# Cross-attention: other row order for the stacked keys and queries, and the maxima's rows in two DMAs

### What is the reference?

```python
# B=2, S=512 queries, 1024 context tokens, HIDDEN=1024, 32 heads of 32; all float32
mu = mean(x); var = mean((x - mu)**2)
xn = (x - mu) * rsqrt(var + 1e-5) * gamma + beta
Q = split_heads(xn @ Wq.T)
K = V = split_heads(ctx)
scores = einsum('bhsd,bhtd->bhst', Q, K) * 32 ** -0.5
scores = where(mask, scores, -inf)
attn = einsum('bhst,bhtd->bhsd', softmax(scores), V)
out = x + merge_heads(attn) @ Wout.T
```

### What does the change do?

A head's 96 stacked rows keep their three products but come in another order. The keys' high part goes to rows 0 to 63, each row twice, by one DMA with a repeated source, and the low part to rows 64 to 95. The queries' two parts lie side by side in one tile `QT` and go to rows 0 to 63 in one DMA, high and low by turns; the high part goes to rows 64 to 95. A step's stacking is 16 DMAs in place of 24, issued all keys first, then all queries, in place of head by head. The bias rows of four heads go in two DMAs (4 partitions to one row each) in place of eight. The semaphores of single heads become `keys_in`, `queries_in` and `bias_in`, for all four heads.

```diff
-STACKED = 6 * 16
+STACKED = 2 * HPG * 16
...
-    QTh = sb("QTh", [P, S], F32R)
-    QTl = sb("QTl", [P, S], F32R)
+    QT = sb("QT", [P, 2, S], F32R)
+    QTh, QTl = QT[:, 0, :], QT[:, 1, :]
...
-            def key_rows(r, h):
-                own = slice(h * HD, (h + 1) * HD)
-                sp.dma_start(KS[r][0:HD, h, :].bitcast(F32), KTh[own, :].bitcast(F32)).then_inc(stack_in[h], 16)
-                sp.dma_start(KS[r][HD:2 * HD, h, :].bitcast(F32), KTl[own, :].bitcast(F32)).then_inc(stack_in[h], 16)
-                sp.dma_start(KS[r][2 * HD:3 * HD, h, :].bitcast(F32), KTh[own, :].bitcast(F32)).then_inc(stack_in[h], 16)
-
-            def query_rows(r, h):
-                own = slice(h * HD, (h + 1) * HD)
-                sp.dma_start(QS[r][0:HD, h, :].bitcast(F32), QTh[own, :].bitcast(F32)).then_inc(stack_in[h], 16)
-                sp.dma_start(QS[r][HD:2 * HD, h, :].bitcast(F32), QTh[own, :].bitcast(F32)).then_inc(stack_in[h], 16)
-                sp.dma_start(QS[r][2 * HD:3 * HD, h, :].bitcast(F32), QTl[own, :].bitcast(F32)).then_inc(stack_in[h], 16)
+            def key_rows(r):
+
+                for h in range(HPG):
+                    own = slice(h * HD, (h + 1) * HD)
+                    sp.dma_start(KS[r][0:2 * HD, h, :].bitcast(F32),
+                                 KTh[own, :].bitcast(F32).unsqueeze(1).to_broadcast([HD, 2, T])).then_inc(keys_in, 16)
+                    sp.dma_start(KS[r][2 * HD:3 * HD, h, :].bitcast(F32), KTl[own, :].bitcast(F32)).then_inc(keys_in, 16)
+
+            def query_rows(r):
+
+                for h in range(HPG):
+                    own = slice(h * HD, (h + 1) * HD)
+                    sp.dma_start(QS[r][0:2 * HD, h, :].bitcast(F32), QT[own, :, :].bitcast(F32)).then_inc(queries_in, 16)
+                    sp.dma_start(QS[r][2 * HD:3 * HD, h, :].bitcast(F32), QTh[own, :].bitcast(F32)).then_inc(queries_in, 16)
...
-                for h in range(HPG):
-                    sp.dma_start(QS[r][BIAS:BIAS + 1, h, :].bitcast(F32), BTh[h:h + 1, :].bitcast(F32)).then_inc(bias_in[h], 16)
-                    sp.dma_start(QS[r][BIAS + 1:ROWS, h, :].bitcast(F32), BTl[h:h + 1, :].bitcast(F32)).then_inc(bias_in[h], 16)
+                sp.dma_start(QS[r][BIAS:BIAS + 1, :, :].bitcast(F32), BTh[:, :].bitcast(F32)).then_inc(bias_in, 16)
+                sp.dma_start(QS[r][BIAS + 1:ROWS, :, :].bitcast(F32), BTl[:, :].bitcast(F32)).then_inc(bias_in, 16)
...
             keys_split(1)
-            for h in range(2):
-                key_rows(1, h)
+            key_rows(1)
             queries_split(1)
             sp.wait_ge(q_done, BATCH * GROUPS)
-            for h in range(2):
-                query_rows(1, h)
-            for h in range(2, HPG):
-                key_rows(1, h)
-                query_rows(1, h)
+            query_rows(1)
...
             def max_item(n, u, i, par):
                 h, st = divmod(i, ST)
-                if st == 0:
-                    pe.wait_ge(stack_in[h], STACKED * (n + 1))
+                if i == 0:
+                    pe.wait_ge(keys_in, STACKED * (n + 1))
+                    pe.wait_ge(queries_in, STACKED * (n + 1))
...
             def scores(n, u, tt, h):
                 q = TT * HPG * n + HPG * tt + h
-                if tt == 0:
-                    pe.wait_ge(bias_in[h], 32 * (n + 1))
+                if tt == 0 and h == 0:
+                    pe.wait_ge(bias_in, 32 * (n + 1))
```

More of the change, by code:

```diff
@@ L245, in build @@
     kt_ready, kt_hi, kt_lo, qt_hi, qt_lo = sem("kt_ready"), sem("kt_hi"), sem("kt_lo"), sem("qt_hi"), sem("qt_lo")
-    stack_in = [sem(f"stack_in{h}") for h in range(HPG)]
+    keys_in, queries_in = sem("keys_in"), sem("queries_in")
     m_ready, mx_freed, bt_ready, bt_hi, bt_lo = (
         sem("m_ready"), sem("mx_freed"), sem("bt_ready"), sem("bt_hi"), sem("bt_lo"))
-    bias_in = [sem(f"bias_in{h}") for h in range(HPG)]
+    bias_in = sem("bias_in")
     sums_turned, recip_ready = sem("sums_turned"), sem("recip_ready")
@@ L320, in stack @@
                 keys_split(n)
-                for h in range(HPG):
-                    key_rows(u % RING, h)
-                    query_rows(u % RING, h)
+                key_rows(u % RING)
+                query_rows(u % RING)
             def bias_rows(n, u):
@@ L359, in _ @@
             keys_split(0)
-            for h in range(HPG):
-                key_rows(0, h)
+            key_rows(0)
             fixed_rows()
@@ L365, in _ @@
             queries_split(0)
-            for h in range(HPG):
-                query_rows(0, h)
+            query_rows(0)
             with sp.Fori(1, GROUPS // 2 - 1) as i:
@@ L522, in key_high @@
                 if not is_first(n):
-                    for h in range(HPG):
-                        act.wait_ge(stack_in[h], STACKED * n)
+                    act.wait_ge(keys_in, STACKED * n)
                 nc.scalar.activation(KTh[:, :], MX[par][:, :], ACT.Copy).then_inc(kt_hi, 1)
@@ L550, in bias_high @@
                 if not is_first(n):
-                    for h in range(HPG):
-                        act.wait_ge(bias_in[h], 32 * n)
+                    act.wait_ge(bias_in, 32 * n)
                 nc.scalar.activation(BTh[:, :], MX[par][0:HPG, 0:S], ACT.Copy).then_inc(bt_hi, 1)
@@ L556, in _ @@
             act.wait_ge(rows_in[0], FIRST_ROWS)
-            for h in range(HPG):
-                act.wait_ge(stack_in[h], STACKED // 2)
+            act.wait_ge(keys_in, STACKED)
             wt_high(0)
@@ L698, in split_queries @@
                 if not is_first(n):
-                    for h in range(HPG):
-                        dve.wait_ge(stack_in[h], STACKED * n)
+                    dve.wait_ge(queries_in, STACKED * n)
                 q = QA[:, bass.ds(n, 1), :].rearrange("p a s -> p (a s)")
-                nc.vector.tensor_copy(QTh[:, :], q).then_inc(qt_hi, 1)
+                nc.vector.tensor_copy(QTh, q).then_inc(qt_hi, 1)
                 dve.wait_ge(qt_hi, n + 1)
-                nc.vector.tensor_tensor(QTl[:, :], q, QTh[:, :].bitcast(F32), ALU.subtract).then_inc(qt_lo, 1)
+                nc.vector.tensor_tensor(QTl, q, QTh.bitcast(F32), ALU.subtract).then_inc(qt_lo, 1)
             def maximum(n, u, i, par):
```

### What does the profiler show before the change?

How to read it: one execution, slowest core, us unless ns; L and a number is a source line. 1 busy time by engine, 2 the same in 40 slices (tenths; PEclk the granted TensorE clock), 3 DMA queues, 4 the chain that set the end, 5 groups by cost and what they waited for, 6 DMA issues and landing times.

```text
span 779.3 us, 11211 instructions
## 1 busy us (share of the span) xinstructions
PE 709.5 (91%) x3585; PEld 403.7 (52%) x3585; DVE 483.7 (62%) x496; ACT 354.5 (45%) x613; POOL 391.3 (50%) x106
## 2 busy tenths in 40 slices
PE   3599999678999999999999999999998999989998
PEld 2478788333444344444444444444443444468886
DVE  7733442058487877778777787777776765742321
ACT  4631112234555665556655556565565656500000
POOL 1000000227386696876967769687695967910000
PEclk9699999879899999999999999999999999989999
DMA  9511100524425234252342523425233212213331
GB/s 346 139 46 55 55 0 1 119 46 115 112 65 124 60 92 103 72 125 59 90 115 61 122 62 89 112 65 121 58 92 85 46 49 83 82 54 108 108 108 54
DMA packets 45407, 68.12 MB, mean 87 GB/s; under 512 B 11300, under 2 KB 27814, under 8 KB 45358
## 3 DMA queue, kind: packets, MB, share of 16 engines
q1 hardware_dynamic: 45332, 67.65, 32.2%
q10 hardware_dynamic: 36, 0.01, 0.0%
HBM read 25.18 MB, written 4.19 MB: 38 GB/s over the span
## 4 chain that ended last, share of the span: by engine, by line
PE 78%; SPq 7%; DVE 6%; DMA 4%; issue 3%; ACT 2%; ACTq 0%; DVEq 0%
PE SX L903 16%; PE MX L883 15%; PE PV L919 14%; PE MX L1047 11%; PE SM L909 6%; PE PV L854 6%; PE SM L854 6%; SPq L330 3%; DMA R<-BTl 3%; SPq L331 2%; PE MX L831 2%; DVE mx L711 1%; DVE BTl L717 1%; ACT BTh L553 1%; PE MX L825 1%
## 5 line engine op out<-in xcount | busy, mean ns | idle before, releaser
L711 DVE TENSOR_REDUCE mx<-MX 128x1 f32<-128x1024 f32 x256 | 302.6, 1218 | 144.9 <-PE MX L883 144.6
L594 ACT ACTIVATE PR<-SX 128x512 f32<-128x512 f32 x512 | 279.8, 594 | 202.2 <-PE SX L903 201.8
L474 POOL TENSOR_TENSOR acc<-acc,PR 128x2048 f32<-128x2048 f32 x64 | 293.1, 4579 | 35.8 <-ACT PR L594 29.4
L903 PE MATMUL SX<-R 99*128 99x512 f32 x512 | 188.6, 441 | 18.5 <-DMA R<-BTl 10.6
L474 POOL TENSOR_TENSOR acc<-PR 128x2048 f32<-128x2048 f32 x16 | 73.4, 4585 | 257.0 <-ACT PR L594 147.5
L883 PE MATMUL MX<-R 97*128 97x512 f32 x512 | 164.7, 418 | 19.3 <-issue 9.9
L903 PEld LDWEIGHTS SX<-R 99*128 99x128 f32 x512 | 91.3, 192 | 139.2 <-ACT PR L594 86.4
L883 PEld LDWEIGHTS MX<-R 97*128 97x128 f32 x512 | 89.3, 190 | 107.8 <-DVE mx L711 65.5
L919 PE MATMUL PV<-PR,C 128*32 128x512 f32 x1024 | 142.2, 628 | 0.1
L1047 PE MATMUL MX<-R 128*128 128x512 f32 x192 | 46.5, 402 | 5.6 <-DVE R L790 5.6
L799 DVE TENSOR_TENSOR PR<-PR,MX 128x512 f32<-128x512 f32 x16 | 11.0, 688 | 58.5 <-PE MX L1047 57.0
(11 more groups left out here) (75 smaller groups left out, 522.5 us busy)
## 6 DMA issues: line engine op xcount, KB each, us to landing
R<-KTh SPq DMA_DIRECT2D x128, 128.0 KB, 2.3
PR<-in_x SPq DMA_DIRECT2D x16, 512.0 KB, 4.1
C<-in_ctx SPq DMA_DIRECT2D x16, 512.0 KB, 3.4
R<-KTl SPq DMA_DIRECT2D x64, 128.0 KB, 2.3
R<-QTh SPq DMA_DIRECT2D x128, 64.0 KB, 2.0
acc<-in_L_xattn_Wq SPq DMA_DIRECT2D x8, 512.0 KB, 3.3
R<-QTl SPq DMA_DIRECT2D x64, 64.0 KB, 2.0
C<-in_L_xattn_Wout SPq DMA_DIRECT2D x8, 512.0 KB, 3.3
```

The costliest lines, as they stand in the source:

```text
L474: nc.gpsimd.tensor_tensor(acc[:, :, :], a, PR[:, tt % RING, :, :], ALU.add).then_inc(pool_used, 1)
L594: nc.scalar.activation(PR[:, tt % RING, h, :], SX[h % 2][:, :], ACT.Exp, scale=SCALE).then_inc(exp_done, 1)
L711: nc.vector.tensor_reduce(mx[:, u % 2, c:c + 1], MX[par][:, :], mybir.AxisListType.X, ALU.max, negate=True).then_inc(mx_freed, 1)
L903: nc.tensor.matmul(SX[h % 2][:, :], KS[u % RING][0:ROWS, h, tt * P:(tt + 1) * P], QS[u % RING][0:ROWS, h, :], start=True, stop=True).then_ ...
```

### How fast was the old version?

| what | value |
|---|---|
| median of 3 runs | 792.84 us (779.21 to 800.15) |
| profiled execution | 781.37 us, span 779.3 us |
| TensorE matmul (PE) busy | 709.5 us, 91% |
| VectorE (DVE) busy | 483.7 us, 62% |
| ScalarE (ACT) busy | 354.5 us, 45% |
| GpSimd (POOL) busy | 391.3 us, 50% |
| main DMA queue | 45332 packets, 67.65 MB, 32.2% of 16 engines |
| chain that ended last | PE 78%, SyncE's queue 7%, DVE 6%, DMA 4% |

### What did the forecast say?

The prediction took TensorE to bound the loop, with gains from its idle time: 16 + 6.3 + 1.5, about 24 us or 3%. It predicted 767 us, range 754 to 783.

### What happened to the run time?

The changed kernel takes 746.11 us (median of 10 runs, 743.14 to 748.14) against 795.34 us (median of 10, 779.21 to 802.69) for the kernel before beside it. Two things changed: the time is 49 us lower, and the spread of 23 us has shrunk to 5. The profiled executions, 781.37 us and 747.79 us, are 33.6 us apart, so about 16 us of the difference between the medians is not to be seen between these two traces.

A forecast was written before the change was run, and what follows sets the result against it.

The forecast's parts named there:

- the late bias rows: End of every step: scores of heads 1 and 3 wait 0.71 and 0.57 us for row DMAs; 15 to 17 us gain.
- The single stall near 150 us: TensorE stands 9.85 us once for the second buffer's later rows; 10 fewer DMAs queued ahead would save 6.3 us.
- the start: Chain through 12 key issues to the first weight split at 32.3 us; four fewer issues, counted as 1.5 us gain.
- The way to slower: Larger DMAs make second-buffer and bias rows land later, or denser TensorE work loses granted clock: 798 us; slower: 0.04.

### Why was the prediction right in direction and too small?

**The main cause is the late bias rows, as forecast, and they were worth 29 us, not 16.** The bias rows carry the negated maxima that a step's scores wait for. With everything of the change but the bias rows in two DMAs the kernel took 775.46 us, with them 746.11: 29.35 us. The forecast took the idle time that the profile puts before the scores of heads 1 and 3, 0.71 and 0.57 us, rounded to 1.2 us, for 14 steps. The step that failed is this sizing, in two ways. First, a gap costs more than its idle time. From the start of head 0's scores to the next transposes of keys it was 357.55 to 361.49 us, 3.94 us; it is now 345.59 to 347.82, 2.23 us: 1.71 us less, where idle time shows 1.28. The other 0.43 us is busy time: two pairs of score matmuls that take 0.73 us each back to back took 0.89 and 1.00 us apart. A plain step went from 32.15 to 30.34 us, so 14 of them give 25.3 us. Second, the gaps cost clock, for which the forecast had no term. In five of 13 steps before, and in three with the stacking changed alone, TensorE's granted clock was 0.95 over the step, and its 165 matmuls took 31.7 us in place of 30.4; with the bias rows in two DMAs it stays at 1.00 there. The traces of the two kernels of 775.46 and 746.11 us put 25.0 us of their difference into 13 steps of attention (419.75 us, and 394.76), 1.7 ahead of them and 2.5 behind.

TensorE's busy time fell by 12.0 us over the kernel, 709.5 against 697.5 us, for the same 3585 matmuls. The clock has about half of it (five steps, 1.3 us each). The Trainium skill, "Perfetto Trace Analysis", in the summary of the profiler window per engine type, says that a TensorE instruction's end is only estimated; this trace is in keeping with it, as a plain step at a clock of 1.00 has 30.4 us of busy time with the gaps and 30.0 without, for the same matmuls. Head 1's gap, named as ScalarE's in the trace, was rightly taken for the same wait: it went with the row DMAs, and stays when only the stacking is changed.

**What the prediction did not see at all: the code of TensorE's loop.** By waiting for the stacked rows once per step and not once per head, the change also shortens the loop body of TensorE's program from 718 to 710 instructions, and with this the spread of 23 us fell to 5. In a longer execution, of 798.67 us, the kernel before loaded its loop's instructions again on both later passes, as 35 blocks on the instruction queue and stalls of 6.39 and 6.62 us at the starts of these passes show; one of 781.37 us loaded 17 blocks, with no such stall. Merging the stacking waits with all the old DMAs kept (710 instructions) gave 783.35 us and a spread of 6.5 us, where the kernel before beside it had 789.64 us and 22. More waits with all the new DMAs (722 instructions) gave 765.81 us, 35 blocks and two stalls. The forecast took the spread of the runs for noise and gave this no term. It also took its savings from a trace of 781.37 us and subtracted them from the median of 792.84: from 781.37 its 24 us lead to about 757, and the profiled execution after, 747.79, is 33.6 us below. The Trainium skill, "Runtime: NRT & Kernel Launch", section "Instruction fetch mechanics", says that TensorE's instruction memory holds 128 KiB, is refilled in blocks of 16 KiB, and that a taken branch to a target outside the current two pages stalls until the target page is fetched. The traces agree on the blocks (0.28 MB in 17) and on the stall, but not on the two pages. Without a reload the loop's second and third passes loaded no block at all. By the block of 256 instructions that the Trainium skill gives there, two pages would not hold a body of 710; the measurement decides. A pass that was loaded again took 9 more blocks (17, 26, 35); no run measured the size of the loop.

**The single stall near 150 us shrank by 3.4 us, not by 6.3, and the start gave 0.3 us, not 1.5.** Near 150 us TensorE waits for the second buffer's rows, and at the start the first split of weights waits behind the issues of key rows. Both terms counted issues at 0.63 us each. But the 256 KB issues of keys take up to 1.46 us when others are under way, and the eight issues before the stall end at 145.7 us, after the last projection, where they were to be done before 144.1. At the start eight issues take 7.0 us, where twelve took 7.7. Fewer DMAs with the same bytes gained little of their own here. The kernel before with fewer waits took 783.35 us, and the one with the new stacking as well 775.46, 7.9 us less; but 7.1 us of that are two stalls (11.42 and 3.11 us, against 6.38 and 1.06) that the fewer waits had themselves made longer than in the kernel before (9.85 us, and none).

**The way to slower** was that larger DMAs land later or that denser work loses clock. The first was in part real: the key rows land 4.3 us after their issue in place of 2.3, and near 185 us TensorE waits 0.80 us for the last queries of the third buffer. From 190 us on it never waits for stacked rows, so in the loop this costs nothing. The second came out the other way: the mean granted clock rose from 0.96 to 0.981.

From 795.34 us, fewer waits alone lead to 783.35, the new stacking to 775.46 and the bias rows to 746.11. The last two steps, 7.9 and 29.35 us, are between kernels with little spread. The first, 12 us, is less certain: medians of the unchanged kernel went from 789.64 to 801.25 us, even side by side, and against its execution without a reload the fewer waits gain nothing. The forecast's sum of 24 us leads from 792.84 to 769 us, not to the 767 it gave. Its range from 754 to 783 rested on 792.84 us; the measured ratio on that base is 756 us, and the measured median itself, 746.11, is below the range.

What stays open: why the kernel before, at 718 instructions, reloads in some executions and not in others, why so few more or less tip it, and whether the loop's size or its place in the program counts; the bound was not searched for. Open too is why only some of the gaps cost clock.

### What carries over to other kernels?

When an engine waits for a row that goes out in many small DMAs, look at when the row of each reader lands, not at the sum of the issues: two, four and eight DMAs gave steps of 30.34, 30.21 and 32.15 us. Price a gap of TensorE by the starts of the instructions around it, not by the idle time alone, and look at the granted clock behind it. When the executions of one program on one core spread in jumps of several us, count the blocks on the instruction queue in a short and in a long one before calling it noise: a few waits less in a large loop body can be worth more than what the waits themselves cost. And take the base of a forecast from the same execution as its terms.

### What did the runs show of the hardware?

Six redundant waits per step in TensorE's program, each already satisfied, cost 19.7 us over the kernel, 746.11 to 765.81, while plain steps kept their 30.34 us: the price is two reloads of the loop, in steps 8.8 and 8.4 us longer than a plain one, of which 6.87 and 6.47 us are standing and the rest is busy time, at a granted clock of 0.91 in these steps.

A gap of 0.7 us in a dense stretch of TensorE can be followed by some 3 us at a lower clock: 0.53 from 293.6 to 297.2 us, where the next eight matmuls took 1.94 us in place of 1.06. Four of five such steps lost 0.7 to 0.8 us, the fifth 2.1.

An issue of SyncE's is not of fixed length: 0.59 us for 128 KB between SBUF tiles, but 1.12 to 1.46 us for 256 KB behind others of its kind, and 1.10 us for the 128 KB issue right behind these.
